# One sum for the expert stage, waits at new experts, and the deviation's power for two blocks at once

### What is the reference?

```python
def _L0_ffn_ref(x, gate_w, w1, b1, w2, b2, ln_g, ln_b):   # E, K, D = 8, 2, 256
    xt = x.reshape(-1, orig_shape[-1])
    scores = xt @ gate_w
    ew, ei = jax.lax.top_k(scores, K)
    ew = jax.nn.softmax(ew, axis=-1)
    mask = ei[None, :, :] == jnp.arange(E)[:, None, None]
    wE = jnp.sum(ew[None, :, :] * mask, axis=-1)
    h = jax.nn.gelu(jnp.einsum('td,edf->etf', xt, w1) + b1[:, None, :], approximate=False)
    o = jnp.einsum('etf,efd->etd', h, w2) + b2[:, None, :]
    y = _layernorm(xt[None, :, :] + o, ln_g[:, None, :], ln_b[:, None, :])
    out = jnp.einsum('et,etd->td', wE, y)
    return out.reshape(orig_shape)
...
x = x + _L0_ffn_ref(_layernorm(x, axis=-1), ...)
```

### What does the change do?

Every block's rows are now added to `out`, and the second sum, its clearing and the final join are gone. A third row of `block_map` holds for every block the count that the other parity's semaphore must have before its add: the whole count up to the block before, less one where the block is not the first of its expert (and not among the first three). GpSimd loads that value for each add. The power is taken for two blocks by one instruction, in even steps; normalisation and add of a block come one step later than before, and mean and variance are kept for four blocks rather than two.

```diff
-                if not more:
-                    for n in range(N // P + 1):
-                        sp.dma_start(acc_dram[n * P:(n + 1) * P, :], y_dram[N:N + P, :]).then_inc(acc_clear, 16)
...
-            for row in range(2):
+            for row in range(3):
                 sp.dma_start(block_map[0:1, row, :], map_i[0:M, row:row + 1]).then_inc(b_moved, 16)
...
+            nc.gpsimd.iota(chain_i[:], pattern=[[0, 1]], base=1, channel_multiplier=1).then_inc(first_ready, 1)
             scatter(range(NT))
...
+            step(nc.vector.tensor_scalar(second[:], starts[:], float(P), None, ALU.add))
+            step(nc.vector.tensor_tensor(second[:], by_block(first), second[:], ALU.is_ge))
+            step(nc.vector.tensor_tensor(second[:], second[:], mine[:], ALU.mult))
+            step(nc.vector.tensor_reduce(same[:], second[:], AX.X, ALU.add))
+            step(nc.vector.scalar_tensor_tensor(out=same[:], in0=first[:], scalar=3.0 * P, in1=same[:], op0=ALU.is_ge, op1=ALU.mult))
+            step(nc.vector.tensor_scalar(chain_i[:], chain_i[:], -2, None, ALU.bitwise_and))
+            step(nc.vector.tensor_scalar(chain[:], chain_i[:], 8.0, None, ALU.mult))
+            step(nc.vector.scalar_tensor_tensor(out=map_f[:, 2:3], in0=same[:], scalar=-16.0, in1=chain[:], op0=ALU.mult, op1=ALU.add))
             nc.vector.tensor_copy(map_i[:], map_f[:]).then_inc(map_ready, 1)
...
+    def wait_other_experts(pool, i, n):
+
+        if not isinstance(i, int) or n > 0:
+            k = slice(n, n + 1) if isinstance(i, int) else bass.ds(i * U + n, 1)
+            pool.wait_ge(added[(n - 1) % 2], pool.value_load(block_map[0:1, 2, k], min_val=16, max_val=M // 2 * 16))
...
-            def deviation(i, n):
-
+            def deviations(i, n):
+
+                pair = scale[:, (n - 1) % 4:(n - 1) % 4 + 2]
                 wait_apart(pool, eps_added, i, n + 1)
-                nc.gpsimd.tensor_tensor(scale[:, n % 4:n % 4 + 1], scale[:, n % 4:n % 4 + 1], half_neg[:, 0:1], ALU.pow).then_inc(scale_ready, 1)
+                nc.gpsimd.tensor_tensor(pair, pair, half_neg[:, 0:2], ALU.pow).then_inc(scale_ready, 1)
 
             def add(i, n):
                 wait(pool, y_ready, i, n + 1)
                 wait_landed(pool, i, n - 2)
+                wait_other_experts(pool, i, n)
                 apart(pool)
-                nc.gpsimd.indirect_dma_start(out=sums_dram[n % 2], out_offset=bass.IndirectOffsetOnAxis(ap=table[:, n % U, 0:1], axis=0),
+                nc.gpsimd.indirect_dma_start(out=out, out_offset=bass.IndirectOffsetOnAxis(ap=table[:, n % U, 0:1], axis=0),
                                              in_=y_out[:, n % 4, :], in_offset=None, compute_op=ALU.add).then_inc(added[n % 2], 16)
 
             def step(i, s):
                 later = not isinstance(i, int)
-                if s >= 1 or later:
-                    deviation(i, s - 1)
-                if s >= 2 or later:
-                    add(i, s - 2)
+                if s % 2 == 0 and (s >= 2 or later):
+                    deviations(i, s - 1)
+                if s >= 3 or later:
+                    add(i, s - 3)
                 wait(pool, sum_done, i, s + GATHER_AHEAD - YR + 1)
                 gather(pool, i, s + GATHER_AHEAD)
...
-            deviation(0, BLOCKS - 1)
+            deviations(0, BLOCKS - 1)
+            add(0, BLOCKS - 3)
             add(0, BLOCKS - 2)
             add(0, BLOCKS - 1)
             for n in range(2):
                 pool.wait_ge(added[n], BLOCKS // 2 * 16)
-            for n in range(NCH * B):
-                part = slice(n * CH, (n + 1) * CH)
-                pool.dma_start(out[part, :], acc_dram[part, :], accum_op=ALU.add, max_dma_last_dim=8192).then_inc(joined, 16)
-            pool.wait_ge(joined, NCH * B * 16)
...
             def normalise(i, n):
 
                 e = of_block(dve, 0, i, n, E - 1)
                 weight = table[:, n % U, 1:2].bitcast(F32)
-                wait(dve, scale_ready, i, n + 1)
+                wait_pair(dve, i, n)
...
-                if s >= 2 or later:
-                    normalise(i, s - 2)
+                if s >= 3 or later:
+                    normalise(i, s - 3)
                 x_low(i, s + 2)
 
             loop(dve, step)
             residual(0, BLOCKS - 1)
             steady(0, BLOCKS - 1)
+            normalise(0, BLOCKS - 3)
             normalise(0, BLOCKS - 2)
             normalise(0, BLOCKS - 1)
```

More of the change, by code:

```diff
@@ L273, in build @@
     expert_id = place("expert_id", [P, E], F32)
-    block_map = place("block_map", [1, 2, BLOCKS + U], I32)
+    block_map = place("block_map", [1, 3, BLOCKS + U], I32)
     slot, entry = place("slot", [P, TOP, NT], U32), place("entry", [P, NT, TOP, 2], U32)
@@ L357, in build @@
     y_dram = nc.dram_tensor("moe_tokens", [N + P, C], F32).ap()
-    acc_dram = nc.dram_tensor("moe_second_sum", [N + P, C], F32).ap()
     slots_dram = nc.dram_tensor("moe_slots", [SLOTS, 2], U32).ap()
@@ L372, in build @@
     pre = [empty_ready, cleared, lo_dve, lo_pool, loaded, consts, whi, *wl.values(), mload, mdone, xh_full, xh_free]
-    acc_clear = sem("acc_clear")
     x_in, x_out, y4_out, xr_in, ctx_in = sem("x_in"), [sem(f"x_out{c}") for c in range(NCH)], sem("y4_out"), sem("xr_in"), sem("ctx_in")
@@ L397, in build @@
     expert_in, expert_high = [sem(f"expert_in{w}") for w in range(2)], sem("expert_high")
-    body = [acc_clear, x_in, *x_out, y4_out, xr_in, ctx_in, d_full, d_free, dve_step, pool_step, ln_stats, ln_rstd, ln_done, hi_done,
+    body = [x_in, *x_out, y4_out, xr_in, ctx_in, d_full, d_free, dve_step, pool_step, ln_stats, ln_rstd, ln_done, hi_done,
             qk_p1, qk_p2, qk_pieces, ones_in, v_ones, *qk_out, stack_in, quad_in, xk_p1, xk_p2, xk_pieces, xk_out, xk_in, xk_ones, v2_ones,
@@ L944, in _ @@
                 if not more:
-                    sp.wait_ge(acc_clear, (N // P + 1) * 16)
                     for w in range(2):
@@ L1498, in build, with moe @@
     batch(B - 1, False)
-    moe(nc, sem, place, overlay, moe_at, qs_at, ks_at, top, ident, half_neg, slot_base, expert_id, block_map, y_dram, acc_dram, slots_dram, w1, b1, w2, b2, ln_g, ln_b, out,
+    moe(nc, sem, place, overlay, moe_at, qs_at, ks_at, top, ident, half_neg, slot_base, expert_id, block_map, y_dram, slots_dram, w1, b1, w2, b2, ln_g, ln_b, out,
         psd, psa, psv, scatter, slots_out, expert_raw, expert_hi, expert_lo, list(wl.values()))
-def moe(nc, sem, place, overlay, moe_at, qs_at, ks_at, top, ident, half_neg, slot_base, expert_id, block_map, y_dram, acc_dram, slots_dram, w1, b1, w2, b2, ln_g, ln_b, out,
+def moe(nc, sem, place, overlay, moe_at, qs_at, ks_at, top, ident, half_neg, slot_base, expert_id, block_map, y_dram, slots_dram, w1, b1, w2, b2, ln_g, ln_b, out,
         psd, psa, psv, scatter, slots_out, expert_raw, expert_hi, expert_lo, load_sems):
@@ L1522, in moe @@
     y_out = place("y_out", [P, 4, C], F32)
-    st, mv = place("moe_st", [P, 2, 6], F32), place("moe_mv", [P, 2, 2], F32)
+    st, mv = place("moe_st", [P, 2, 6], F32), place("moe_mv", [P, 4, 2], F32)
     scale = place("moe_scale", [P, 4], F32)
     M = BLOCKS + U
-    b1_raw, b2_raw, b1_hi, b1_lo, b2_hi, b2_lo, zeros_f, cnt, cnt_i, ends, starts, at_row, first, over, mine, term, map_f, map_i = overlay(
+    b1_raw, b2_raw, b1_hi, b1_lo, b2_hi, b2_lo, zeros_f, cnt, cnt_i, ends, starts, at_row, first, over, mine, term, map_f, map_i, chain_i, chain, second, same = overlay(
         late_at, ("b1_raw", [E, FE], F32), ("b2_raw", [E, C], F32),
@@ L1531, in moe @@
         ("first", [P, 1], F32), ("over", [P, E], F32), ("mine", [P, E], F32), ("term", [P, E], F32),
-        ("map_f", [P, 2], F32), ("map_i", [P, 2], I32))
+        ("map_f", [P, 3], F32), ("map_i", [P, 3], I32),
+        ("chain_i", [P, 1], I32), ("chain", [P, 1], F32), ("second", [P, E], F32), ("same", [P, 1], F32))
     assert top[0] <= nc.sbuf_usable_end
@@ L1593, in _ @@
             sp.wait_ge(map_ready, 1)
-            for row in range(2):
+            for row in range(3):
                 sp.dma_start(block_map[0:1, row, :], map_i[0:M, row:row + 1]).then_inc(b_moved, 16)
-            sp.wait_ge(b_moved, 6 * 16)
+            sp.wait_ge(b_moved, 7 * 16)
             sp.wait_ge(tab_in0, 32)
@@ L1648, in _ @@
             step(nc.vector.tensor_scalar(at_row[:], at_row[:], float(-E * N), None, ALU.add))
-            dve.wait_ge(first_ready, 1)
+            dve.wait_ge(first_ready, 2)
             def by_block(a):
@@ L1676, in moe @@
     added = [sem(f"moe_added{n}") for n in range(2)]
-    sums_dram = (out, acc_dram)
-    joined = sem("moe_joined")
     def loop(engine, step):
@@ L1698, in wait_landed, with wait_pair @@
             engine.wait_ge(added[n % 2], count * 16)
+    def wait_other_experts(pool, i, n):
+        if not isinstance(i, int) or n > 0:
+            k = slice(n, n + 1) if isinstance(i, int) else bass.ds(i * U + n, 1)
+            pool.wait_ge(added[(n - 1) % 2], pool.value_load(block_map[0:1, 2, k], min_val=16, max_val=M // 2 * 16))
```

(12 more changed lines are left out.)

### Where does the old version spend its time?

One profiled execution on the slowest core, in us unless ns is written; L12 is line 12 of the kernel. 1 busy time (PEld: TensorE's weight loads), 2 busy tenths in 40 slices (PEclk: granted clock), 3 DMA queues, 4 the chain that ended last, 5 costly groups with the idle time before them and its releaser, 6 DMA issues. The chain is left out here.

```text
span 1955.0 us, 32885 instructions
## 1 busy us (share of the span) xinstructions
PE 1586.5 (81%) x10699; PEld 1014.8 (52%) x10700; DVE 1163.0 (59%) x2882; ACT 805.0 (41%) x1600; POOL 590.1 (30%) x694
## 2 busy tenths in 40 slices
PE   4699887978997879699888796998858809999992
PEld 3243575443435754434367534443744407888881
DVE  6776463547754644588455446773425456877882
ACT  3266533333665324246643241565423443333330
POOL 5101144210012352000134420001330045877784
PEclk9699998887999989789999797999988959999996
DMA  5542207122512081243022612432243343443446
GB/s 175 90 54 56 44 16 154 56 74 38 66 44 44 16 180 34 75 61 55 28 58 35 154 32 76 59 55 87 61 74 93 105 91 55 65 63 64 65 65 113
DMA packets 111826, 138.30 MB, mean 71 GB/s; under 512 B 38660, under 2 KB 91804, under 8 KB 109236
## 3 DMA queue, kind: packets, MB, share of 16 engines
q1 hardware_dynamic: 86004, 83.62, 21.9%
q0 software_dynamic: 25680, 52.86, 12.5%
HBM read 89.97 MB, written 54.13 MB: 74 GB/s over the span
## 5 line engine op out<-in xcount | busy, mean ns | idle before, releaser
L1028 ACT ACTIVATE probs<-psa 128x512 f32<-128x512 f32 (+3 forms) x928 | 428.0, 516 | 396.2 <-PE psa L1359 239.1
L1154 DVE TENSOR_REDUCE negp<-psd 128x1 f32<-128x512 f32 (+3 forms) x768 | 385.0, 552 | 127.3 <-PE psd L1350 95.5
L1348 PE MATMUL psd<-ks,qs 96*128 96x512 bf16 (+3 forms) x768 | 268.8, 364 | 38.3 <-PEq L404 18.0
L1356 PE MATMUL psa<-qs,ks 98*128 98x512 bf16 (+3 forms) x768 | 251.9, 342 | 19.3 <-DMA qs<-mrow 12.8
L1295 PE MATMUL psv<-probs,v 128*32 128x512 f32 (+4 forms) x2048 | 235.3, 534 | 0.0
L857 POOL CAST mpiece<-negp 128x16 bf16<-128x16 f32 (+1 forms) x48 | 9.6, 200 | 638.0 <-DVE negp L1139 340.9
L1348 PEld LDWEIGHTS psd<-ks,qs 96*128 96x128 bf16 x768 | 77.3, 101 | 211.3 <-DVE negp L1154 135.9
L1159 DVE TENSOR_REDUCE negp<-psd 128x2 f32<-128x308 f32 x256 | 112.0, 474 | 95.0 <-PE psd L1448 93.1
L1356 PEld LDWEIGHTS psa<-qs,ks 98*128 98x128 bf16 x768 | 75.9, 100 | 90.4 <-ACT probs L1028 35.7
L1350 PE MATMUL psd<-hide_q,identb 128*128 128x128 bf16 x512 | 120.8, 239 | 0.0
L1359 PE MATMUL psa<-hide_k,identb 128*128 128x128 bf16 x512 | 111.2, 224 | 0.0
(11 more groups left out here) (280 smaller groups left out, 3869.3 us busy)
## 6 DMA issues: line engine op xcount, KB each, us to landing
qs<-xq_pieces SPq DMA_DIRECT2D x96, 128.0 KB, 6.8
ks<-qk_pieces SPq DMA_DIRECT2D x78, 128.0 KB, 4.3
qs<-qk_pieces SPq DMA_DIRECT2D x156, 64.0 KB, 5.8
qk_pieces<-piece POOLq DMA_DIRECT2D x24, 384.0 KB, 3.1
w_raw<-w SPq DMA_DIRECT2D x16, 512.0 KB, 4.9
xq_pieces<-piece POOLq DMA_DIRECT2D x16, 384.0 KB, 6.4
moe_second_sum<-moe_tokens SPq DMA_DIRECT2D x33, 128.0 KB, 2.6
y<-x SPq DMA_DIRECT2D x4, 1024.0 KB, 5.6
```

The source lines that it names most:

```text
L1028: nc.scalar.activation(probs[:, n % PR, off:], psa[:, n % NA, off:], ACT.Exp, scale=D ** -0.5).then_inc(exp_done, 1)
L1154: nc.vector.tensor_reduce(negp[:, slot_, a // CH, at:at + 1], psd[:, u % ND, 0:b - a], AX.X, ALU.max, negate=True).then_inc(d_free, 1)
L1348: last = nc.tensor.matmul(bank[:, 0:bnd - a], qs[0:KS, i // TPC, h, i % TPC * P:(i % TPC + 1) * P], ks[0:KS, h, a:bnd], start=True, stop=n ...
L1356: last = nc.tensor.matmul(bank[:, off:], ks[0:KSM, h, j * P:(j + 1) * P], qs[0:KSM, c, h, off:], start=True, stop=not diag)
```

### How fast was the old version?

| what | us |
|---|---|
| median of 3 executions (1955.1 to 1968.73) | 1959.03 |
| profiled execution, its own time | 1956.77 |
| its span | 1955.0 |
| busy: PE, DVE, ACT, POOL | 1586.5, 1163.0, 805.0, 590.1 |
| granted TensorE clock, mean | 0.896 |
| indirect adds, both sums | 72, from 1634.2 to 1924.5 |

### Faster or slower?

New time over old: 0.9942, so faster.

| | kernel before | changed kernel |
|---|---|---|
| median, 14 executions each | 1960.11 us | 1950.53 us |
| lowest to highest | 1955.1 to 1968.73 | 1945.26 to 1955.21 |
| span of the profiled execution | 1955.0 us | 1951.0 us |
| ratio | | 0.9942, 95% interval 0.9927 to 0.9958 |

The changed kernel is 9.6 us faster by the medians, half of the 20.3 us that I forecast.

What follows compares the result with a forecast made beforehand. TensorE was taken to bound the expert stage, its end unchanged; the 26.7 us join goes, and three chained adds from 1922 plus half a microsecond end the span near 1934.7, 20.3 us earlier. Predicted 1939 us, range 1932 to 1950.

Steps and rivals of the forecast that it cites:

- The join goes: End of the kernel: the 26.7 us after the last add's landing are the second sum's join, and all go.
- Block 69 is normalised behind the loop and the empty blocks wait for one another: Stage's end: adds 69, 70 and 71 follow one another from near 1922, three links of 4.05 us, to 1934.2.
- The 72 blocks end where they did: Expert stage: TensorE, busy 67.65 of 70 us, near 4.05 us a block, is untouched, so the blocks' end stays.
- GpSimd has room for the value load, and a wait at a new expert is nearly free: GpSimd's step: 3.2 us plus gaps; value load costs 0.3; waits ask for adds started 4 us before, landing after 3.75.
- The rival: Expert stage: load and waits cost GpSimd over 1 us a block, giving back 29 us: 1968 us; chance of slower 0.05.
- The longer map, the iota and the clearing of the second sum cost or bring nothing: Ahead of the stage: map ready by about 1585, scatters beyond 1598; iota 0.3 us; clearing beside attention counts as nothing.
- The sum: Whole span: from 1955.0 us to near 1934.7, 20.3 us earlier, with half a microsecond to finish.
- the chance of 0.52 for over 1%: Whole kernel: chance 0.52 of being faster by over 1%, beside 0.43 within 1% and 0.05 slower.

Runs made afterwards that it cites:

- the second half alone: Kernel before with the power for two blocks at once, normalisation and add one step later, two sums and join kept: 1969.51 us, ratio 1.0015.
- the first half alone: Changed kernel with one power per block, normalisation and add one step earlier again; one sum, value load and waits kept, no join: 1952.05 us, ratio 0.9939.

### Why was the prediction half right?

The main cause of the outcome is the join at the end of the kernel. After the last indirect add it adds a second sum of 4 MB to the output by DMA, with TensorE, VectorE and ScalarE idle; with the join alone left out, the time from the start of the last add to the end fell from 30.5 to 6.5 us, 23.9 us less. The changed kernel does without it and gives some 14 us of it back, so that 9.6 us are left by the medians (1960.11 to 1950.53 us) and 10.2 in the two traces from the first residual of the stage on.

**The join goes.** Right in kind, too large by 2.3 us. I had counted all time behind the last landing, 26.7 us less half a microsecond, as the join's. But 2.7 us of closing follow the last landing in every version without a join: 6.5 to 6.8 us from the start of the last add to the end, of which the landing is 3.8.

**Block 69 is normalised behind the loop and the empty blocks wait for one another.** Right that they would; mis-sized in the length of a link and in their number. I forecast three links of 4.05 us from 1922 on, so that the last add would start 13.0 us after the last residual. It started 16.9 us after it (7.4 before the change). A link is a landing of 3.8 us and 0.8 us until the next add starts, 4.6 us; with a wait in front of every add of the stage it was 4.74 us over 71 adds. And five blocks are empty, 67 to 71, not three: as a link is longer than the 4.1 us in which a block comes, the adds fell behind from block 67 on, within the loop. With the last three adds made independent the last one started 11.45 us after the last residual, 5.5 us earlier. The normalisation one step later costs, in the kernel before, 2.6 us alone and 3.0 with the power for pairs. That was in my 13.0 us, not in the miss.

**The 72 blocks end where they did.** Wrong. This was the step of the sum that failed outright: from the first residual of the stage (the line that adds it to a block's result) to the last they took 295.7 us instead of 291.7, though TensorE's own work is the same. I read TensorE's 67.65 busy us in 70 as the only limit, and a block as near 4.05 us, where the 71 steps before were 4.11 us each. VectorE, with 56 us of 70 busy, was left out: the chain of work that ended last runs through it for some 48 of the 250 us from 1650 to 1900 before, and for 113 in the changed kernel. With the second half alone (power for pairs, one step later) the steps took 1.9 us more, of which 1.3 with being one step later alone; with the first half alone (one sum, value load, waits) 3.0 us more. Of these 3.0, 2.1 lie in one operation, the `tensor_scalar` that normalises: it takes 0.41 us, but up to 0.69 where it starts 0.50 to 0.68 us after an indirect add has started on GpSimd, and only the versions with one sum have the two in that place more than once. With the first half alone the step behind such a long operation was longer by as much in seven cases of eight. Counted as above, VectorE holds 111 of the 250 us with the first half alone and 37 with the second half alone: it is the single sum that hands the pace to VectorE, and what the later normalisation costs is lost in a way that stays open.

**GpSimd has room for the value load, and a wait at a new expert is nearly free.** Right for GpSimd's own time in the changed kernel: the load takes 0.29 us, and in 70 us GpSimd is busy for 48.5. Adds that wait for a new expert start 4.6 to 4.7 us after the one before, but there is one of them in eight or nine, and but for 0.35 us at one of them, of which 0.29 come back with the next block, the steps there are no longer than with two sums and the same late normalisation. That holds because of the step of delay: with one sum and the early normalisation the wait of the third add cost 0.57 us. What I did not see is that these waits shift the adds against VectorE's operations, the 2.1 us above. The rival, a GpSimd that falls behind by 0.4 us a block and gives 1968 us, happened only when every add was made to wait: 1981.75 us.

**The longer map, the iota and the clearing of the second sum cost or bring nothing.** The map was ready at 1587.9 us in the changed kernel, with the scatters running to 1601.5; the second iota took 0.13 us. In the batch that no longer holds the clearing the changed kernel ran 3.40 us behind at its start, 3.32 some 185 us later and 3.06 at its last power, but 0.5 and 2.0 in between, so no gain from it shows, and one under some 3 us could not be told apart. The barrier ahead of the stage came 1.9 us later after the scatters' end than before; counted in the same way, the other three kernels with the old map came 0.6 to 1.5 us later than the kernel before, and the other three with the longer map 1.1 to 4.3 us. So the longer map may cost a microsecond or two there, which the forecast put at nothing; no run separates it.

**The sum.** Forecast -20.3 us in the stage, measured -10.2. The miss of 10.1 us is 3.9 in the steps, 4.0 in the chain (16.93 - 12.96) and 2.2 in the closing. The time of 1950.53 us lies above the range of 1932 to 1950 by half a microsecond. The forecast started from a median of 1959.03 us, and from there the measured ratio gives 1947.7, inside it. In both readings the point of 1939 us was too low by more than 8 us, and the chance of 0.52 for over 1% went to what did not come: 9.6 us are 0.5%.

### What carries over to other kernels?

- Before a tail is counted as won, look how long the end of the kernel takes behind the last landing in any version, and take that off: here 2.7 us.
- A semaphore that must see a DMA land before the next may start makes a chain of landing and restart (4.6 to 4.7 us here). Compare that with the time in which the work comes, 4.1 us here: one wait in eight is nearly free, a run of them accumulates. Blocks that hold nothing still pay it: exempting the last three gave 5.5 us here.
- Where two engines take turns in the chain that sets the pace, as TensorE and VectorE here, a change that leaves the work of both as it is can still slow the stage, by moving their operations against those of a third engine or by one step. Here it was 0.05 us a block and 4 us in all; read the chain by engine, and not only the busiest engine, before a stage is counted as unchanged.

### What was not expected of the hardware?

- A 128x256 `tensor_scalar` on VectorE (median 0.41 us) took 0.53 to 0.72 us when it started 0.49 to 0.68 us into an indirect add of 1.6 us on GpSimd, 30 times in eight traces, and always ended 1.2 us after the add's start. It took its usual 0.41 when it started less than 0.44 us or 1.3 to 1.6 us into the add. The other VectorE operations of the stage kept their times in that place: the one of 0.66 us that makes `hT_lo` started there over 100 times.
- The time from the landing of an indirect DMA to the start of the next that waits for it was 0.80 to 0.85 us at the end of the changed kernel, of which 0.56 to 0.58 are a pause behind the wait that names no releaser, and 1.61 us in front of the very last one, 1.36 of it such a pause. The kernel before has a pause of 1.40 us in front of its last add too.
- The same stretch repeats to 0.1 us within the expert stage, 291.74 and 291.67 us for 71 steps, while the part ahead of it wandered by 12 us between the same two executions with the same code (last power at 1555.57 and 1567.52 us), and whole executions of the kernel before by 14 to 20 us.
